# Expert weights split by ScalarE, attention's first rows turned during the experts, and a border chain of six slots

### What is the reference?

```python
x = x + _L0_ffn_ref(_layernorm(x), Wg, We, be)        # 8 experts, top 2
x = x + _L1_xattn_ref(_layernorm(x), ctx_1024, ...)    # quantised cross attention, 257 context rows per sequence
x = x + _L1_attn_ref(_layernorm(x), ...)               # selective scan over 512 channels x 16 states
x = x + _L1_ffn_ref(_layernorm(x), ...)                # 8 experts, all summed, gelu

# _L1_attn_ref, its end
y = y * silu(z)
y = y @ out_proj_w.T + out_proj_b
r = y + residual                                       # residual: the normalised x
return (r - mu) * rsqrt(var + LN_EPS) * ln_gamma + ln_beta
```

### What was edited?

1. `l0_gates`: the scaled fp16 part and the scaled fp32 copy of the expert weights are made by ScalarE ahead of its other work; GpSimd subtracts them, and only behind the features.
2. The first four loads of context rows and the first two turns of them move from the head of `l1_attention` into `l0_experts`, with their tiles allocated for both. Semaphores of earlier stages are cleared at the end of `l0_experts` and one for each sequence of `l1_attention`, instead of all ahead of it.
3. `l1_inner`: GpSimd adds the output product's bias to the residual before it is stored and the norm's shift to x. In `l1_blocks` the ones-row matmul and the shift disappear.
4. `l1_blocks`: `DELAY` is 6 instead of 5. VectorE's residual moves from slot 0 to slot 1 in two halves, the norm to slot 2, the second moments to slot 4, its norm, the transposes, the features and the rests all to slot 5, the logits to slot 6.

```diff
 l0_gates
         @block.gpsimd
         def _(e):
             G.start(e)
+            all_pool(e, A, G, n, c.parts)
             for j in range(CJ):
-                e.wait_ge(w_loaded[j], 16)
-                e.tensor_scalar(we[j][:, :], we[j][:, :], W_SCALE, None, ALU.mult).then_inc(G("scaled"), 1)
-                e.wait_ge(*G.at("scaled", 0, j))
-                e.tensor_copy(c.we[0][:, j, :], we[j][:, :]).then_inc(G("w0"), 1)
-                e.wait_ge(*G.at("w0", 0, j))
-                e.tensor_tensor(c.we[1][:, j, :], we[j][:, :], c.we[0][:, j, :], ALU.subtract).then_inc(G("w1"), 1)
-            all_pool(e, A, G, n, c.parts)
+                e.wait_ge(w_split, 2 * j + 2)
+                e.tensor_tensor(c.we[1][:, j, :], we[j][:, :], c.we[0][:, j, :], ALU.subtract).then_inc(w_rest, 1)
+            e.wait_ge(w_rest, CJ)
...
         @block.scalar
         def _(e):
             A.start(e)
+            for j in range(CJ):
+                e.wait_ge(w_loaded[j], 16)
+                e.activation(c.we[0][:, j, :], we[j][:, :], ACT.Copy, scale=W_SCALE).then_inc(w_split, 1)
+                e.wait_ge(w_split, 2 * j + 1)
+                e.activation(we[j][:, :], we[j][:, :], ACT.Copy, scale=W_SCALE).then_inc(w_split, 1)
             ln_scalar_std(e, V, A, n, 0, c)
             all_scalar(e, T_, A, n, c.parts)
...
 l0_experts, SyncE
+            for u in range(2):
+                e.wait_ge(c.cq_kept[u], 16 * TILES // 2)
             fetch(0)
             for t in range(TILES):
                 if t + 1 < TILES:
                     fetch(t + 1)
+                if t in (1, 2, 3, 4):
+                    e.dma_start(c.cq[t - 1][:, :, :], c.d["cqs"][t - 1]).then_inc(c.c_in[t - 1], 16)
+                if t in (8, 9):
+                    k = t - 8
+                    e.wait_ge(c.c_in[k], 16)
+                    e.dma_start_transpose(c.xT[k][:, :, :, :].rearrange("p b x t -> p (b x) t"),
+                                          c.cq[k][:, :, :].rearrange("p m f -> p (m f)")).then_inc(c.x_in[k], 16)
...
+            clear_spent(e, spent)
             e.wait_ge(pr.moved, 32)
             e.wait_ge(sent, 32)
+            for k in range(2):
+                e.wait_ge(c.x_in[k], 16)
...
 l1_attention, SyncE
-            clear_spent(e, spent)
-            for u in range(2):
-                e.wait_ge(c.cq_kept[u], 16 * TILES // 2)
-            for g in range(4):
-                load(g)
-            fetch(0)
-            fetch(1)
+            turn_keys(0)
+            turn_keys(2)
             fetch_last(0)
             fetch_last(1)
-            turn_keys(0)
-            turn_keys(2)
             for b in range(B):
+                clear_spent(e, spent[b:b + 1])
...
 l1_inner
+        @block.gpsimd
+        def _(e):
+            resid.start(e)
+            shifted.start(e)
+            for i in range(BLOCKS):
+                at = slice(i * KT_, (i + 1) * KT_)
+                e.wait_ge(*N.at("norm", 0, i * KT_ + KT_ - 1))
+                e.tensor_tensor(res[:, at, :], n.xn[:, at, :], over(c.row["out_b"], [P, KT_, C], 1), ALU.add).then_inc(resid("done"), 1)
+            for i in range(BLOCKS):
+                at = slice(i * KT_, (i + 1) * KT_)
+                e.tensor_tensor(c.X[:, at, :], c.X[:, at, :], over(c.row["m_beta"], [P, KT_, C], 1), ALU.add).then_inc(shifted("done"), 1)
...
 l1_blocks
-FIRST, DELAY = UNITS + 2, 5
+FIRST, DELAY = UNITS + 2, 6
...
+        TURN = DELAY - 1
...
 PE, project: the bias row's product is gone
                     for q in range(DC):
-                        e.matmul(out, gz[:, q, k * P:(k + 1) * P], w_out[:, q, :], start=(q == 0), stop=False)
-                    m = e.matmul(out, c.ones[0:1, 0:P], c.row["out_b"][0:1, :], start=False, stop=True)
+                        m = e.matmul(out, gz[:, q, k * P:(k + 1) * P], w_out[:, q, :], start=(q == 0), stop=(q == DC - 1))
...
 PE, in the slot
+                if p == TURN:
+                    turn(b, 0)
+                    turn(b, 1)
                 for n in steps[1:]:
                     hidden(n)
...
-                if p == 3:
-                    turn(b, 0)
-                    turn(b, 1)
-                if p == 4:
+                if p == TURN + 1:
                     logits(b)
...
 POOL, in the slot
-                if p == 1:
+                if p == 2:
                     gain(b)
...
-                if p == 1:
-                    shift(b)
-                if p == 4:
+                for n in steps[1:]:
+                    low(n)
+                if p == TURN:
                     rest(b, 0)
                     rest(b, 1)
-                for n in steps[1:]:
-                    low(n)
...
 DVE, in the slot
-                    if p == 0 and j == 3:
-                        residual(b)
-                    if p == 1 and j == 1:
+                    if p == 1 and j > 0 and j < 3:
+                        residual(b, j - 1)
+                    if p == 2 and j == 1:
                         normalised(my, my_std, my_normed, b, r)
-                    if p == 2 and j == 2:
+                    if p == TURN - 1 and j == 1:
                         e.wait_ge(*affine.at("done", b))
                         moments(e, own, fg_var, fg, c.X[:, rows(b), :])
-                    if p == 3 and j == 0:
+                    if p == TURN and j == 0:
                         normalised(fg, fg_std, fg_normed, b, c.X[:, rows(b), :])
```

More of the change, by code:

```diff
@@ L1286, in __init__, with sem @@
     def __init__(self, nc, ctx):
-        sb, _, sem = tensors(nc, ctx, "pr")
+        sb, _, _ = tensors(nc, ctx, "pr")
+        self.sems = []
+        def sem(name):
+            self.sems.append(ctx.enter_context(nc.semaphore(f"pr_{name}")))
+            return self.sems[-1]
         self.w = {k: sb(f"w{k}", [P, CJ, o]) for k, o in NAMES}
@@ L1409, in l0_gates @@
         T_ = Steps(sem("tensor"), ALL_T + ["logits", ("gate_t", BLOCKS)])
-        G = Steps(sem("pool"), CJ * ["scaled", "w0", "w1"] + ALL_G)
+        G = Steps(sem("pool"), ALL_G)
+        w_split, w_rest = sem("w_split"), sem("w_rest")
         block = ctx.enter_context(nc.Block())
@@ L1506, in l0_experts @@
 def l0_experts(nc, c, pr):
+    spent = SPENT[:]
+    SPENT.clear()
     with ExitStack() as ctx:
@@ L1711, with l1_attention @@
 K1 = P + 1
-def l1_attention(nc, c):
-    spent = SPENT[:]
+def l1_attention(nc, c, prepared):
+    spent = SPENT[:] + prepared
     SPENT.clear()
@@ L1719, in l1_attention @@
         sb, ps, sem = tensors(nc, ctx, "t")
-        xT = [sb(f"xT{u}", [P, BPT, 2 * CJ, P], BF16) for u in range(2)]
         kn = [sb(f"kn{u}", [P, 2, 2, P // 2]) for u in range(2)]
@@ L1732, in l1_attention @@
         on = [sb(f"on{u}", [P, BPT, 4, HD]) for u in range(2)]
-        cq = [sb(f"cq{u}", [P, 2 * BPT, C], BF16) for u in range(4)]
+        cq, xT, c_in, x_in = c.cq, c.xT, c.c_in, c.x_in
         qr, xr = Rows(sb, sem, "q"), Rows(sb, sem, "x")
@@ L1748, in l1_attention @@
         last_in = [sem(f"last_in{u}") for u in range(2)]
-        x_in = [sem(f"x_in{u}") for u in range(2)]
         k_in = [sem(f"k_in{u}") for u in range(DEEP // 2)]
@@ L1752, in l1_attention @@
         placed = [sem(f"placed{i}") for i in range(BLOCKS)]
-        c_in = [sem(f"c_in{u}") for u in range(4)]
         own = Tally(sem("own"))
@@ L2234, in l1_inner @@
         ssm = [sb(f"ssm{u}", [NR, BT]) for u in range(2)]
+        res = sb("res", [P, TILES, C])
         lg, na, ez, wz, lz, dz, mz, step = (sb(f"dt_{k}", [P, TILES]) for k in
@@ L2248, in l1_inner @@
                                   (("x_t", DC), ("z_t", DC), ("rows_t", 1), ("lg_t", 1)))
-        spread = sem("spread")
+        spread, resid, shifted = sem("spread"), done(sem, "resid"), done(sem, "shifted")
         block = ctx.enter_context(nc.Block())
@@ L2255, in _ @@
             e.dma_start(w_x[:, :, :], c.d["l1_w_x"]).then_inc(loaded, 16)
-            e.wait_ge(*N.at("norm", 0))
             for i in range(BLOCKS):
-                e.dma_start(c.d["xns"][i], n.xn[:, i * KT_:(i + 1) * KT_, :]).then_inc(xn_out, 16)
+                e.wait_ge(*resid.at("done", i))
+                e.dma_start(c.d["xns"][i], res[:, i * KT_:(i + 1) * KT_, :]).then_inc(xn_out, 16)
             for i in range(BLOCKS):
@@ L2515, in l1_blocks @@
             b, p = post(s)
-            ring += [("hidden", n) for n in hiddens(s)]
+            ring += [("hidden", n) for n in hiddens(s)[:1]]
+            ring += [("turn", 2 * b + k) for k in range(2) if p == TURN]
+            ring += [("hidden", n) for n in hiddens(s)[1:]]
             ring += [("out", 2 * b + k) for k in range(2) if p == 0]
-            ring += [("turn", 2 * b + k) for k in range(2) if p == 3]
-            ring += [("logits", b)] if p == 4 else []
+            ring += [("logits", b)] if p == TURN + 1 else []
         order = {step: k for k, step in enumerate(ring)}
@@ L2588, in _ @@
                     e.dma_start(r[:, :, :], c.d["xns"][0]).then_inc(r_in, 16)
-                if b < BLOCKS - 1 and p == 8:
```

(47 more changed lines are left out.)

### What did one profiled run look like?

One profiled execution on the slowest core, in us unless ns is written; L12 is line 12 of the kernel. 1 busy time (PEld: TensorE's weight loads), 2 busy tenths in 40 slices (PEclk: granted clock), 3 DMA queues, 4 the chain that ended last, 5 costly groups with the idle time before them and its releaser, 6 DMA issues. The chain is left out here.

```text
span 1858.1 us, 33564 instructions
## 1 busy us (share of the span) xinstructions
PE 1370.2 (74%) x12612; PEld 769.2 (41%) x12612; DVE 1293.3 (70%) x2324; ACT 1003.0 (54%) x1837; POOL 767.5 (41%) x808
## 2 busy tenths in 40 slices
PE   6998347988278768778837934444798789689898
PEld 4544124656243345555523320002354345345566
DVE  3697799951868656777656429997996897896110
ACT  1675335432244356878644343332796797786454
POOL 2354000000622334434400006664796797788433
PEclk8999668989679878878968865556899899889999
DMA  6496100000133567768513347995674465451000
GB/s 250 170 362 236 54 0 0 1 1 0 64 113 120 187 142 133 127 126 138 80 34 115 93 113 184 211 225 140 162 178 105 93 170 123 102 140 43 1 12 12
DMA packets 152100, 211.84 MB, mean 114 GB/s; under 512 B 107039, under 2 KB 112095, under 8 KB 138880
## 3 DMA queue, kind: packets, MB, share of 16 engines
q1 hardware_dynamic: 151940, 209.70, 44.2%
HBM read 154.85 MB, written 31.75 MB: 100 GB/s over the span
## 5 line engine op out<-in xcount | busy, mean ns | idle before, releaser
L2705 POOL TENSOR_TENSOR mf_st<-mf_st,mf_c_rep 128x1024 f32<-128x1024 f32 x128 | 301.5, 2355 | 289.8 <-DVE mf_st L2779 289.7
L2779 DVE TENSOR_TENSOR_SCAN mf_st<-mf_dA,mf_u_ps 128x512 f32<-128x512 f32 x256 | 310.4, 1213 | 0.0
L2607 PE MATMUL mf_y_ps<-mf_st,c_consts 128*32 128x512 f32 x512 | 140.8, 772 | 161.4 <-POOL mf_st L2705 106.0
L2649 PE MATMUL mf_eh<-mf_parts,mf_w 128*128 128x512 f16 x768 | 198.7, 398 | 26.6 <-POOL mf_parts L2728 11.8
L2890 ACT ACTIVATE mf_dA<-c_dt,c_neg_a 128x496 f32<-128x496 f32 x256 | 165.9, 701 | 91.3 <-DVE mf_st L2779 90.4
L2669 PE MATMUL mf_ey<-mf_w,mf_hid 128*128 128x256 f16 x1536 | 192.9, 277 | 0.0
L2773 DVE TENSOR_TENSOR mf_u_ps<-mf_st,mf_b_ps 128x512 f32<-128x512 f32 x256 | 177.8, 695 | 18.7 <-DMA mf_st<-xs 7.2
L2732 POOL TENSOR_TENSOR mf_hid<-mf_g,mf_hid 128x512 f16<-128x512 f32 x128 | 148.4, 1160 | 94.4 <-ACT mf_g L2907 94.3
L2669 PEld LDWEIGHTS mf_ey<-mf_w,mf_hid 128*128 128x128 f16 x1536 | 152.8, 100 | 50.6 <-issue 7.1
L2904 ACT ACTIVATE mf_hid<-mf_eh,c_vecs 128x512 f16<-128x512 f32 x128 | 88.0, 687 | 97.1 <-PE mf_eh L2649 96.7
L1447 POOL TENSOR_SCALAR mg_we<-mg_we 128x2048 f32<-128x2048 f32 x2 | 10.8, 5382 | 300.9 <-DMA mg_we<-in_l_we 300.9
(11 more groups left out here) (503 smaller groups left out, 2765.5 us busy)
## 6 DMA issues: line engine op xcount, KB each, us to landing
mf_st<-xs SPq DMA_DIRECT2D x64, 1024.0 KB, 7.2
a_ctx_t<-in_ctx_t SPq DMA_DIRECT2D x16, 1024.0 KB, 9.0
a_ctx_n<-in_ctx_n SPq DMA_DIRECT2D x16, 1024.0 KB, 8.1
cqs<-a_whole_rows SPq DMA_DIRECT2D x16, 512.0 KB, 6.9
mo_raw<-in_l_w SPq DMA_DIRECT2D x16, 512.0 KB, 4.1
ws<-mo_split SPq DMA_DIRECT2D x32, 256.0 KB, 2.5
t_cq<-cqs SPq DMA_DIRECT2D x16, 512.0 KB, 4.6
mf_w<-ws SPq DMA_DIRECT2D x32, 256.0 KB, 9.0
```

The source lines that it names most:

```text
L2607: m = e.matmul(y_ps[T * j:T * j + T, :], c.pick[:, gg, :], st[u % RING][:, j, :], start=(gg == 0), stop=(gg == 3))
L2649: m = e.matmul(bank("hidden", n)[:, :], w1[q][w][:, j, f * P:(f + 1) * P], parts[b % 2][x][:, j, :], start=(j == 0 and w + x == 0), stop=( ...
L2705: e.tensor_tensor(half(u, h), half(u, h), over(c_rep[u // UNITS % 2][:, :], [P, 2, BT], 1), ALU.mult).then_inc(hcs("done"), 1)
L2779: e.tensor_tensor_scan(st[u % RING][:, j, :], dA[:, n % AHEAD, :], u_ps[j % 2][:, :], 0.0, ALU.mult, ALU.add).then_inc(hs("done"), 1)
```

### What were the times without the change?

| what | value |
|---|---|
| median of 3 runs | 1870.27 us (1866.86 to 1878.13) |
| the profiled execution's own time | 1859.84 us |
| its span | 1858.1 us |
| busy: PE, DVE, ACT, POOL | 74%, 70%, 54%, 41% |
| granted TensorE clock, mean | 0.84 |
| `l0_gates` | about 472 to 531 us of the span |
| `l0_experts` | about 532 to 638 us |
| `l1_attention` starts | about 640 us |
| `l1_blocks` | 1099 us to the end |

### What was expected?

Three places were each taken as bound by a readable wait: gates, attention's head and VectorE at the borders. 11 + 15 - 1 + 31 - 2 - 5 = 49 us off 1870 gave 1821 us, range 1801 to 1843.

### Faster or slower?

New time over old: 0.9737, so faster.

The kernel after takes 1821.2 us (median of 4 runs, 1817.23 to 1823.95) beside 1868.57 us before (4 runs): 0.9737 of it, 95% interval 0.9696 to 0.9778, or 47 us less. The profiled execution after has a span of 1820.5 us and a mean granted clock of 0.84; that of before has a span of 1858.1 us and took 1859.84 us, 9 us under the median of its kernel, while that of after took 1822.25 us, 1 us over its own. So the two traces account for 37.6 us only, and a later paragraph shows where the other 10 are.

A forecast was written before the change was run, and what follows sets the result against it.

The forecast's parts named there:

- The gates, sized at 11 us: Gates: with ScalarE splitting weights, VectorE's norms and GpSimd no longer hold each other up; 11 us off.
- the norms were to end 5.5 us after the root: Gates: with ScalarE splitting, the root comes near 486.5 us and the norms end near 492.
- Attention's head: Start of attention: TensorE waits 17.52 us for the turned rows; with the rows already there about 15 us go.
- the extra transfers: Experts: the extra transfers run under the experts' products, counted as +1 us.
- The inner stage, +5: Inner stage: GpSimd's eight new passes of 2.3 us hold VectorE's norms; +5 us.
- The borders, the step that failed: Borders between scan blocks: one slot later, VectorE's waits give about 11 of 16 us each, less at the first; 31 off.
- forecast: 5: Behind the last scan, where TensorE bounds: one more slot of hidden layers is left over; about +5 us.
- Bias row and shift, the term that was too small: Behind the last scan: 2.5 us less for the bias row, set against the left-over slot's +5.
- 31 less 2: Scans and behind: 31 us off at the borders, less 2 net for the tail's +5, bias row and idle time.
- The contrary case: Borders: TensorE delays scans 4 us at each of three, inner stage pays 18.6, tail 5; about 1879 us; slower 0.02.

### Why was the prediction right in its time and wrong about the borders?

- Main cause of the outcome. Waits and holds of the engine that bounds each stage got shorter, most of all VectorE's at the borders between blocks of scans. The kernel went from 1868.57 to 1821.2 us because four stretches got shorter at once: the scans by 24.7 us (587.6 to 562.9), attention's head with the experts by 16.9 (122.3 to 105.4), the gates by 11.6 to 13.3 (from 65.1 in three runs with the old gates to 53.5, and to 51.8 with this part alone), and what lies behind the last scan by 0.9, against 5.1 us more at the head of the inner stage. These make 49 to 51 us, beside 47 measured. Each part was also timed alone, and the four gains (8.7, 16.4, 14.6 and 19.4 us) add up to 59; the intervals of the five times, 4 to 8 us each way, leave it open whether the parts take anything from each other beyond the 1.3 us that the scans show below.
- The gates, sized at 11 us. Right, and for the reason given, that VectorE's norms and GpSimd's weight passes hold each other up: with nothing but the split moved to ScalarE, VectorE's sixteen norms fell to 9.18 us, from 27.28 in the trace of before and 22.9 in three others, and the kernel took 1854.8 us beside 1869.4. Inside this step one term was too short: the norms were to end 5.5 us after the root and took 9.18, since GpSimd's passes over the features still ran beside them; sixteen such norms without GpSimd took 5.26. The hold-up is an exclusive one: VectorE's operation waits for GpSimd's whole pass, as a sum of eight elements shows that took 2.38 us under a pass of 2.34 and takes some 0.2 alone. The Trainium skill, page "SBUF — State Buffer", section "SBUF: two separate sides", states that the two engines share a port pair as "an exclusive lock, not a bandwidth split", for VectorE's operations in a two-port mode, or with two inputs in SBUF while GpSimd's operation reads SBUF. The trace agrees: the sum has two inputs in SBUF, and VectorE's statistics of one input took 1.38 us beside such a pass and 1.41 without one.
- Attention's head, 15 us off because TensorE need no longer wait for the turned rows, less 1 for the extra transfers. Right: with it alone the stretch up to the first key product shrank by 16 to 17 us and the kernel took 1850.4 us beside 1869.8. The extra transfers cost nothing that can be seen. How much of it is the clearing of semaphores, which also left the head, no run shows.
- The inner stage, +5 for GpSimd's passes against the norms. Right: 23.6 us up to the first projection with bias and shift moved alone, 18.4 before. With the first passes held back until the norms were done it was 18.4 again, but the convolution then took the hold: up to the first scan the stage took 143.0 us in place of 140.8, and the kernel, run once, 1820.9.
- The borders, the step that failed. The prediction credited 31 us to the chain between two blocks of scans being one slot later. With six slots alone the scans lost 11.1 us, the stretch behind them grew by 2.6 (forecast: 5), and the kernel took 1861.1 us beside 1869.8. The waits that it read did go: 43.2 to 11.7 us for the output product and the affine part together, and 4.1 us more for the experts' products. It took a wait removed for time saved. Of the 35.6 us, 12.1 came back as waits for the logits and for the scan's sums, and 12.8 as busy time. VectorE's small operations on the moments, which had run after a wait while GpSimd was idle for 4.00 us, now meet GpSimd's passes and are held by them: 13.7 us for what took 2.0. In the kernel after it is the same: the two waits fell from 43.2 to 1.3 us, 13.3 us of other waits came in, and VectorE is busy 9.1 us longer.
- Bias row and shift, the term that was too small. The prediction counted 2.5 us for the bias row, behind the last scan alone, and nothing for the shift. Moved alone they took 14.9 us off the scans and 4.8 off the stretch behind them, for 5.2 in the inner stage; the kernel took 1853.4 us beside 1869.8. Their time stood in the very waits that the prediction gave to the slots: VectorE's wait for the output product fell by 9.9 us and that for the affine part by 4.9, 14.8 of the scans' 14.9. Both stand on the chain for which VectorE stood still, and each border got shorter by about their own length, 2.5 and 2.35 us.
- So in this part the sum was right by luck: two errors cancelled. Scans and the rest behind them were forecast 29 us shorter (31 less 2) and came 25.6 shorter. Six slots and the moved passes treat the same waits and yet nearly add up: alone they take 11.1 and 14.9 us off the scans, 26.0 in all, and together 24.7. The slots' own part, on top of the other, is 9.8 us in the scans less 3.9 behind them.
- The contrary case, a slower kernel because transposes, features and rests share one slot and TensorE passes its delay to the scans: TensorE did pass a delay to VectorE, 9.3 us of waits for the logits over three borders, but the borders as a whole got shorter.
- What stays open: why TensorE was granted another clock in one run than in others of the same code. The gates' logits products took 9.94 us at a granted clock of 0.70 and 13.66 at 0.50, and attention's key products took 273 to 276 us at 0.87 and 279 to 290 at 0.82 to 0.85. That the clock is all of attention's difference is not shown.

### What carries over to other kernels?

A wait on the engine that bounds a stage is an upper bound for what a later slot gives back: ask what stands next in the chain, and which passes of other engines the freed operations will meet; here 35.6 us of waits removed gave 11.1 us. Work that stands on a chain for which that engine waits is worth its full length there, even where it is a one-row matmul or a pass on an engine with time to spare, and moving it to another stage costs only what it meets there (here 19.7 us gained for 5.2). Where two traces are compared, take the length of untouched stages from several runs first: here one stage that the change doesn't touch varied by 16 us.

### What did the runs show of the hardware?

- A VectorE operation on four or eight elements took up to 2.4 us when it met a GpSimd pass over 128x1024 f32 (2.34 us), 0.16 to 0.2 us otherwise, and a convolution step with two inputs in SBUF took 2.75 us in place of 0.78 (8.25 and 2.33 us for three). The scans and the products beside them, which read or write PSUM, kept 1213 and 695 ns in all traces.
- The norms, in the same place, took 5.26 us for sixteen without GpSimd's passes and 11.36 with four of them between.
- The same 64 logits products took 9.94 us at a granted clock of 0.70 in one run and 13.66 us at 0.50 in another.
- GpSimd and VectorE at a border: while VectorE waited for GpSimd's add, GpSimd ran out of work behind it (4.00 us idle), and VectorE's next small operations took 0.16 us each; with the wait gone, a chain of four of them took 0.85, 1.19, 2.26 and 1.20 us.
